# Scores over 64 rotary dimensions, with keys made per head and two key chunks at a time on the row halves of TensorE

### What is the reference?

```python
B, S, D, L, C = 4, 512, 512, 1601, 128      # as the inputs have them
H, K, D_CQ, R = 16, 128, 384, 64
xn    = layernorm(x)
q_hk  = (xn @ Wq.T).reshape(B, S, H, K)
q_big = rope(einsum('bshk,hkq->bshq', q_hk, w_kc_q))        # 384 wide
kv_r  = rope(ctx)                                           # 128 wide
q_r   = einsum('bshq,hqr->bhsr', q_big, W_qr)               # 64 wide
k_r   = einsum('bld,hdr->bhlr', kv_r, W_kr)                 # 64 wide
attn  = softmax(einsum('bhsr,bhlr->bhsl', q_r, k_r))
ctx_c = einsum('bhsl,bld->bhsd', attn, kv_r)
x     = x + (einsum('bhsd,hkd->bshk', ctx_c, w_kc_kv).reshape(B, S, H * K)) @ Wo.T
x     = x + ffn(layernorm(x))                               # 8 experts, top 2 by a router
```

### What was edited?

The query product runs with the 384 x 64 matrix W_qr given twice side by side, so that the 64-wide query stands in rows 0 to 63 and again in rows 64 to 127. The keys of each head are computed, two copies in the same way (`keys`, 4 chunks of three matmuls, with a high and a low part taken by ScalarE and VectorE). The scores contract over 64 rows: chunk 2cp on the rows 0 to 63, chunk 2cp + 1 on the rows 64 to 127, issued by turns. The maximum is taken of two chunks in one instruction. G, its scratch in HBM and its folding are gone. The keys of the next head go through `item_bank` at four places of a head. To make room, the exponentials have one buffer instead of two, staging buffers lie over others, the rotary table of the keys is loaded again for each batch, and the residual is loaded straight into `x1`.

```diff
-CHUNKS = [(c * CH, min(CH, L + 1 - c * CH), min(CH, L - c * CH)) for c in range(4)]
+CHUNKS = [(0, 402, 402), (402, 402, 402), (804, 400, 398), (1202, 400, 399)]
+MAX_KEYS = (402, 399)
+KEYS_AT = [(0, 1), (0, 3), (2, 1), (3, 1)]
...
-    e32 = [sb(f"e32_{p}", [P, L + 1]) for p in (0, 1)]
+    e32 = sb("e32", [P, LK])
...
+            def keys(n, p, c, bank):
+                if c == 0:
+                    pe.wait_ge(wk_lo, n + 1)
+                lo, width, _ = CHUNKS[c]
+                split_product(bank[:, 0:width], [w[:] for w in wk[p]], [k[:, lo:lo + width] for k in kvT],
+                              True, True).then_inc(kr_ready, 1)
+            def keys_between(n, p, c):
+                if c == 0:
+                    pe.wait_ge(qc_lo, n)
+                elif c == 1:
+                    pe.wait_ge(kr_lo, n * 4 + 1)
+                else:
+                    pe.wait_ge(rope_mult, n * 3 + c)
+                keys(n, p, c, item_bank)
...
-            def scores(at, t, c):
-                lo, width, _ = CHUNKS[c]
-                if t == 0 and c == 0:
+            def scores(at, t, cp):
+                if t == 0 and cp == 0:
                     pe.wait_ge(qc_lo, at.n + 1)
+                    pe.wait_ge(kr_lo, at.n * 4 + 4)
                 if t > 0 or at.h != 0:
-                    pe.wait_ge(exp_done, at.n * 16 + (4 * t + c - 3))
-                q = [w[:, t * P:(t + 1) * P] for w in qc[at.p]]
-                split_product(score_bank[:, c, 0:width], q, [k[:, lo:lo + width] for k in kvT], True, True).then_inc(scores_ready, 1)
+                    pe.wait_ge(exp_done, at.n * 16 + (4 * t + 2 * cp - 2))
+                for i, (a, k) in enumerate(((0, 0), (1, 0), (0, 1))):
+                    for half in (0, 1):
+                        c = 2 * cp + half
+                        lo, width, _ = CHUNKS[c]
+                        rows = slice(half * R, (half + 1) * R)
+                        mm = nc.tensor.matmul(score_bank[:, c, 0:width], qc[at.p][a][rows, t * P:(t + 1) * P],
+                                              kr[at.p][k][rows, lo:lo + width], start=i == 0, stop=i == 2)
+                        if i == 2:
+                            mm.then_inc(scores_ready, 1)
...
-            def fold_score(n, bank):
-                pe.wait_ge(score_loaded, n * 16 + 16)
-                for m in range(QT):
-                    mm = nc.tensor.matmul(bank[:, m * P:(m + 1) * P], score_in[:, m * P:(m + 1) * P],
-                                          score_in[:, CQ:CQ + C], start=True, stop=True)
-                mm.then_inc(made_g, 1)
...
                     for c in range(4):
-                        if at.has(0):
-                            scores(at, t, c)
+                        if at.has(0) and c % 2 == 0:
+                            scores(at, t, c // 2)
...
                         if t > 0 and at.has(0):
                             turn(n, at.h, t - 1, c, outputs_before(n, t, c, at.has(-1)))
...
+                        if at.has(1) and (t, c) in KEYS_AT:
+                            keys_between(n + 1, 1 - at.p, KEYS_AT.index((t, c)))
                     if t == 0:
...
                         if at.has(1):
+                            pe.wait_ge(kr_lo, n * 4 + 6)
                             chain_a(n + 1)
...
+            def keys_hi(n, p, c, bank):
+                act.wait_ge(kr_ready, n * 4 + (c + 1))
+                lo, width, _ = CHUNKS[c]
+                hi(kr[p][0][:, lo:lo + width], bank[:, 0:width]).then_inc(kr_hi, 1)
...
+            def keys_lo(n, p, c, bank):
+                dve.wait_ge(kr_hi, n * 4 + (c + 1))
+                lo, width, _ = CHUNKS[c]
+                low(kr[p][1][:, lo:lo + width], bank[:, 0:width], kr[p][0][:, lo:lo + width]).then_inc(kr_lo, 1)
...
-                    for c, (_, _, width) in enumerate(CHUNKS):
-                        if at.has(0):
-                            dve.wait_ge(scores_ready, n * 16 + (4 * t + c + 1))
-                            nc.vector.tensor_reduce(mx[:, c:c + 1], score_bank[:, c, 0:width], AX.X, ALU.max).then_inc(max_part, 1)
+                    for c in range(4):
+                        if at.has(0) and c % 2 == 0:
+                            dve.wait_ge(scores_ready, n * 16 + (4 * t + c + 2))
+                            nc.vector.tensor_reduce(mx[:, c:c + 2], score_bank[:, c:c + 2, 0:MAX_KEYS[c // 2]], AX.X, ALU.max).then_inc(max_part, 1)
...
-                so_far = x_next if first else x1
-                nc.vector.scalar_tensor_tensor(x1[:, j, :], out, recip[:, p, j:j + 1], so_far[:, j, :],
+                nc.vector.scalar_tensor_tensor(x1[:, j, :], out, recip[:, p, j:j + 1], x1[:, j, :],
                                                ALU.mult, ALU.add).then_inc(op_done, 1)
```

More of the change, by code:

```diff
@@ L62, in heads_of @@
     for h in (0, 1):
-        step(Place(h, n0 + h, h % 2, first, stored=None if first else b))
+        step(Place(h, n0 + h, h % 2, first, b=b))
     with eng.Fori(1, H // 2 - 1) as i:
@@ L108, in build, with attention @@
                     for name, shape in EARLY.items()]
-            experts(nc, mem, sem, x1_dram, x1_stored, early, kept[0], experts_in, weights_in, proj_w, out)
-def attention(nc, mem, sem, x, kv, w_first, w_fold, w_score, fold_g, fold_o, rope_q, rope_k, x1_dram,
-              x1_stored, expert_inputs):
+            experts(nc, mem, sem, x1_dram, x1_stored, early, kept[0], experts_in, weights_in, proj_w,
+                    everyone(norm_w), out)
+def attention(nc, mem, sem, x, kv, w_first, w_fold, fold_o, rope_q, rope_k, x1_dram, x1_stored,
+              expert_inputs):
@@ L126, in attention @@
     xnT = pair("xnT", [P, KD, S])
-    wq = pair("wq", [P, D])
+    wq_hi = sb("wq_hi", [P, D], F32R)
+    with ExitStack() as shared:
+        wq_in = over(shared, "wq_in", [P, D])
+    wq = (wq_hi, sb("wq_lo", [P, D], F32R))
     wr = pair("wr", [P, 2 * CQ])
+    wr_in = sb("wr_in", [P, 2 * CQ])
+    wk = [pair(f"wk{p}", [P, C]) for p in (0, 1)]
+    wk_in = sb("wk_in", [P, C])
     qk = pair("qk", [P, S])
-    qr = pair("qr", [P, QT, S])
-    x_next = sb("x_next", [P, ST, D])
-    trig_k = sb("trig_k", [P, 2, LT, C // 2])
+    qr_hi = sb("qr_hi", [P, QT, S], F32R)
@@ L133, in attention @@
     cos_q = sb("cos_q", [P, QT, S])
     sin_q = sb("sin_q", [P, QT, S])
-    straight = sb("straight", [P, QT, S])
+    with ExitStack() as shared:
+        x_next = over(shared, "x_next", [P, ST, D])
+        stats = over(shared, "stats", [P, ST, 6])
+        mv = over(shared, "mv", [P, ST, 2])
+        var, std, rstd = (over(shared, name, [P, ST]) for name in ("var", "std", "rstd"))
+    with ExitStack() as shared:
+        straight = over(shared, "straight", [P, QT, S])
+    qr = (qr_hi, sb("qr_lo", [P, QT, S], F32R))
@@ L136, in attention @@
     turned_q = sb("turned_q", [P, QT, S])
-    with ExitStack() as shared:
-        fold_in = shared.enter_context(nc.sbuf_tensor("fold_in", [P, C + D], F32))
-        score_in = shared.enter_context(nc.sbuf_tensor("score_in", [R, CQ + C], F32))
+    kvT = pair("kvT", [P, LK])
+    fold_in = sb("fold_in", [P, C + D])
     xn = [sb(f"xn{p}", [P, D]) for p in (0, 1)]
[L142 to L147, removed]
@@ L148, in attention @@
     kvl = pair("kvl", [P, LT, C])
+    kr = [pair(f"kr{p}", [P, LK]) for p in (0, 1)]
     wo = pair("wo", [P, D])
@@ new lines, in load_inputs, with load_residual, load_query @@
+                sp.dma_start(trig_k[:], rope_k).then_inc(rotary_in, 16)
+            def load_residual(b, first):
+                if not first:
+                    sp.wait_ge(x1_stored, b * 16)
+                sp.dma_start(x1[:], x[bass.ds(b, 1)].rearrange("a (t p) d -> p (a t) d", p=P)).then_inc(x1_loaded, 16)
+            def load_query(h, before):
+                if before is not None:
+                    sp.wait_ge(qa_ready, before)
+                sp.dma_start(wq_in[:], one(w_first, h)[:, 0:D]).then_inc(wq_loaded, 16)
@@ new lines, in load_rotary, with load_keys, load_out @@
+            def load_rotary(h, before):
+                if before is not None:
+                    sp.wait_ge(wr_lo, before)
+                sp.dma_start(wr_in[:], one(w_first, h)[:, D:WK]).then_inc(wr_loaded, 16)
+            def load_keys(h, before):
+                if before is not None:
+                    sp.wait_ge(wk_lo, before)
+                sp.dma_start(wk_in[:], one(w_first, h)[:, WK:WK + C]).then_inc(wk_loaded, 16)
+            def load_out(h, before):
+                sp.wait_ge(wo_lo, before)
+                sp.dma_start(wo_in[:], one(fold_o, h)).then_inc(wo_loaded, 16)
@@ new lines, in load_fold, with store_o, place @@
+            def load_fold(h):
+                if not (isinstance(h, int) and h == 0):
+                    sp.wait_ge(made_o, h)
+                sp.dma_start(fold_in[:], one(w_fold, h)).then_inc(fold_loaded, 16)
+            def store_o(h):
+                sp.wait_ge(copied_o, h + 1)
```

(114 more changed lines are left out.)

142 lines of the change are left out of this document (56 added, 86 removed).

### Where does the old version spend its time?

The page is one execution under the profiler, slowest core; times in us unless marked ns, Lnnn a source line. Parts: engine busy times, 40 slices in busy tenths (PEclk is TensorE's granted clock), DMA queues, the critical chain, the costliest instruction groups (busy, mean ns, idle before and its releaser), DMA issues. The chain is left out here.

```text
span 2876.9 us, 50846 instructions
## 1 busy us (share of the span) xinstructions
PE 2734.5 (95%) x16308; PEld 2344.0 (81%) x16308; DVE 2094.3 (73%) x4258; ACT 1702.7 (59%) x4063; POOL 812.1 (28%) x632
## 2 busy tenths in 40 slices
PE   5999999988999999979999999799999997999997
PEld 4888888877888888858888888588888886788886
DVE  6777777776777777767777777677777776767765
ACT  4666666655666666646666666466666666434443
POOL 2333333322333333123333332233333330111111
PEclk9999999999999999989999999899999999999999
DMA  3111111020000000110100001100000005001000
GB/s 103 39 39 38 38 38 35 26 72 30 27 26 26 26 26 22 44 42 27 32 26 26 26 26 46 39 28 26 26 26 26 26 13 202 20 28 33 29 26 26
DMA packets 58217, 106.08 MB, mean 37 GB/s; under 512 B 6404, under 2 KB 29192, under 8 KB 56456
## 3 DMA queue, kind: packets, MB, share of 16 engines
q1 hardware_dynamic: 54984, 92.26, 10.0%
q0 software_dynamic: 2560, 8.39, 0.9%
q10 hardware_dynamic: 576, 4.19, 0.4%
HBM read 89.09 MB, written 15.73 MB: 36 GB/s over the span
## 5 line engine op out<-in xcount | busy, mean ns | idle before, releaser
L594 ACT ACTIVATE eT_hi<-turn_bank 128x512 fp32r<-128x512 f32 (+1 forms) x1024 | 528.9, 518 | 393.2 <-PE turn_bank L444 373.3
L726 DVE TENSOR_TENSOR eT_lo<-turn_bank,eT_hi 128x512 fp32r<-128x512 f32 (+1 forms) x1024 | 596.0, 583 | 76.4 <-ACT eT_hi L594 76.4
L658 ACT ACTIVATE e<-score_bank,nmax 128x402 f32<-128x402 f32 (+1 forms) x1024 | 595.1, 598 | 91.3 <-DVE nmax L844 84.3
L837 DVE TENSOR_REDUCE mx<-score_bank 128x1 f32<-128x402 f32 (+1 forms) x1024 | 578.5, 566 | 57.6 <-PE score_bank L391 57.6
L444 PE MATMUL turn_bank<-ident,e 128*128 128x128 f32 (+1 forms) x3328 | 547.8, 278 | 15.6 <-DVE eT_lo L726 12.3
L444 PEld LDWEIGHTS turn_bank<-ident,e 128*128 128x128 f32 (+1 forms) x3328 | 395.3, 140 | 147.0 <-issue 67.6
L389 PE MATMUL score_bank<-kvT_hi,qc_hi 128*128 128x402 f32 (+1 forms) x1024 | 420.3, 410 | 8.3 <-DVE qc_lo L726 5.2
L391 PE MATMUL score_bank<-kvT_hi,qc_lo 128*128 128x402 f32 (+1 forms) x1024 | 354.0, 346 | 0.0
L390 PE MATMUL score_bank<-kvT_lo,qc_hi 128*128 128x402 f32 (+1 forms) x1024 | 353.4, 345 | 0.0
L336 POOL TENSOR_TENSOR wo_lo<-wo_in,wo_hi 128x512 fp32r<-128x512 f32 x64 | 83.9, 1311 | 809.2 <-ACT wo_hi L594 809.2
L336 POOL TENSOR_TENSOR qr_lo<-straight,qr_hi 128x512 fp32r<-128x512 f32 x188 | 240.6, 1294 | 249.3 <-ACT qr_hi L594 249.3
(11 more groups left out here) (165 smaller groups left out, 5026.9 us busy)
## 6 DMA issues: line engine op xcount, KB each, us to landing
wq_in<-in_w_first SPq DMA_DIRECT2D x64, 256.0 KB, 2.6
wr_in<-in_w_first SPq DMA_DIRECT2D x64, 192.0 KB, 2.4
wo_in<-wo_scratch SPq DMA_DIRECT2D x48, 256.0 KB, 2.7
wr_in<-g_scratch SPq DMA_DIRECT2D x48, 192.0 KB, 2.4
early_ew<-in_expert_w SPq DMA_DIRECT2D x8, 1024.0 KB, 16.1
fold_in<-in_w_fold SPq DMA_DIRECT2D x16, 320.0 KB, 3.1
x_next<-in_x SPq DMA_DIRECT2D x4, 1024.0 KB, 6.1
wo_scratch<-wo_in SPq DMA_DIRECT2D x16, 256.0 KB, 2.1
```

The source lines that it names most:

```text
L594: return nc.scalar.activation(out, in_, ACT.Copy)
L658: nc.scalar.activation(e32[t % 2][:, lo:lo + width], score_bank[:, c, 0:width], ACT.Exp, bias=nmax[:, at.p, t:t + 1], accum_out=sums[:, at ...
L726: return nc.vector.tensor_tensor(out, full, f32(high), ALU.subtract)
L837: nc.vector.tensor_reduce(mx[:, c:c + 1], score_bank[:, c, 0:width], AX.X, ALU.max).then_inc(max_part, 1)
```

### What were the times without the change?

| what | before |
|---|---|
| time, median of 3 | 2880.53 us |
| span of the profiled execution | 2876.9 us |
| TensorE matmuls, busy | 2734.5 us, 95% |
| TensorE weight loads, busy | 2344.0 us, 81% |
| VectorE, busy | 2094.3 us, 73% |
| ScalarE, busy | 1702.7 us, 59% |
| GpSimd, busy | 812.1 us, 28% |
| score matmuls, mean of one | 345 to 410 ns, 1024 of each of the three kinds |
| an exponential of 128x402, mean, and its sum read-out | 598 ns and 207 ns |
| HBM read / written | 89.09 MB / 15.73 MB |

### Did it help?

Change in run time: +5.3%.

| what | before | after |
|---|---|---|
| time, median | 2880.93 us (4 runs) | 3031.42 us (3030.73 to 3035.25, 4 runs) |
| ratio | | 1.0527, 95% interval 1.0512 to 1.0541 |
| span of the profiled execution | 2876.9 us | 3029.2 us |
| a steady head, folding over (mean of 38 and 39 heads) | 34.66 us | 37.15 us |
| one batch, first scores of the second to first scores of the third | 593.7 us | 636.6 us |

The kernel is slower by 5.3%, about 151 us. The head times in this document are distances between the first score matmuls of two heads on TensorE's timeline; the means leave out batch 0 and the heads at the edges of a batch.

A forecast was written before the change was run, and what follows sets the result against it. TensorE was taken as the bound, busy 197.76 of 200 us; 4.9 us saved on scores, less keys 2.5, form 0.7 and waits 1.2, left 0.5 us a head, 32 over 64 heads: near 2845 us, range 2765 to 2950.

The forecast's parts named there:

- The halves run side by side: Score matmuls on TensorE: the two row halves overlap, so eight pairs cost 8 x 0.63 = 5.0 us a head.
- The way to a slower kernel that the prediction ranked first: Scores: halves do not overlap, the head grows by 2.5 us or more, 3040 us; chance of slower overall 0.32.
- The price of changing the form: Going into and out of half-row form at each pair: 0.7 us a head, estimated from 0.09 us after transposes.
- second way to a slower kernel: Score pairs: halves overlap but each of 16 changes costs 0.2 us, about 2950 us; chance of slower overall 0.32.
- 4.9 us less for the scores: Scores in a head: sixteen chunks at about 9.9 us become eight pairs at 5.0 us.
- TensorE's time for the keys: Key matmuls in each head: four added chunks, 4 x 0.63 = 2.5 us.
- 1.2 us of new waits: TensorE, in a head, waits for VectorE before the third and fourth group and for two exponentials before the next pair.
- VectorE's saving: VectorE in a head: 1 us less in maxima, at about 0.9 us a pair, against 2 us more for low parts.
- Batch 0 and the edges: Batch 0 loses G's folding, about 8 us; each batch's start gains keys, 2 us each, 8 us; both guesses.

### Why was the prediction wrong?

The prediction was 2845 us, 36 us faster; the kernel took 3031.42 us, 151 us slower, outside the range up to 2950. In a head of a batch's steady part it expected 0.5 us less, and the head grew by 2.5 us, from 34.66 to 37.15. In what follows a pair is the six score matmuls of two key chunks, issued by turns to the two row halves, and a change of form is TensorE's step between matmuls on all 128 rows and matmuls on a half.

**The main cause.** It is the keys that are made for every head. With the keys of one head used for all 16 of a batch, so that no others are made, the changed kernel took 2882.12 us, 0.9995 times the kernel before. Of the loss, about a third is the key matmuls (with them alone put back 2929.67 us, 1.6% above the kernel before), and about two thirds, 3.7%, is what follows them: every key chunk must be rounded by ScalarE and reduced by VectorE out of the one bank through which the query chain runs too, and TensorE waits for that at four places of a head, 1.6 us in all. The other half of the story is that the row halves, which should have paid for the keys, brought nothing: without the keys the head took 34.67 us, against 34.66 before.

**The halves run side by side: right.** Two score matmuls on the two row halves start within one slot of 0.18 us, where one full-height matmul took 0.18. The Trainium skill, "TensorE: Matmul & The Clock Gate", Part 3, says that matmuls on different row groups run at the same time; the trace agrees. The way to a slower kernel that the prediction ranked first, no overlap and 3040 us, came near the measured time by luck, and not by its mechanism.

**The price of changing the form: mis-sized.** The prediction took 5.0 us a head for eight pairs and 0.7 for going in and out, 5.7 in all; the 0.7 was extrapolated from the 0.09 us that a score matmul lost after transposes. Measured, a pair takes 0.75 us, and neighbours lose 0.06 to 0.23 each; against 8 x 0.54 = 4.3 us at bare pace this is about 2.6 us of form changes, 6.9 us in all, so 1.2 us a head more than predicted. The Trainium skill, "TensorEngine Tiling (Array Packing)", section Key Properties, says that changing the tiling mode drains TensorE. The 0.75 us of a half-row pair against the 0.54 of three slots fits this, though no run here shows that it is a drain. The prediction had this as its second way to a slower kernel, at 0.2 us for each of 16 changes, and 2.6 us over 16 is 0.16, so that way came true nearly in full. It was under-priced there too: 4.9 us less for the scores, 2.5 for keys, 3.2 for the changes and the prediction's own 1.2 of waits make 2.0 us more a head, about 3010 us and not 2950.

**TensorE's time for the keys: right in size.** Predicted 2.5 us a head, measured 2.8 in place, the difference being again the form of the pair that follows.

**The waits for the keys: the step that failed most.** The prediction allowed 1.2 us of new waits, and looked for them in VectorE's load and in the exponentials that must end before a pair. It counted the keys' four low parts as 2 us of VectorE's time, and put at nothing what TensorE waits for them. Read from TensorE's starts (a stretch's mean less what the same stretch takes where nothing is waited for) its waits are about 3.1 us a head against 1.1 before, so 2.0 new ones. 1.6 of them are waits for the keys' low parts: with the key matmuls in place and their high and low parts left out, the head took 35.51 us, 1.64 less than with them. A key chunk's way from the end of its matmuls through ScalarE and VectorE to the next matmul into the same bank took 1.4 to 1.9 us, of which about 1.2 is the way itself and the rest other work that stands ahead of it. VectorE's amount of work was not the matter: with the maxima cut short, which relieves VectorE of 26 us in each 200, the changed kernel came down by 0.8% only, the kernel before by 1.0%, and the waits for keys stayed. Of the waits that the prediction did name there are some 0.4 us, not 1.2, for low parts of the transposed exponentials, most of them ahead of the projection; waits of the scores for an exponential are 6.9 us in the whole kernel by the profile's count.

**The transposes: a term that was not in the sum.** A tile's 13 transposes came as 4, 4, 4 and 1 between score chunks and now come as 8 and 5. Where no form changes and nothing is waited for they take 0.79 us (in the kernel with scores on all rows) and 0.52 us (in the one with the key matmuls alone), against 0.72 and 0.44 before, some 0.6 us a head. With the 1.2 us for the form and the 0.8 by which new waits passed 1.2, this is 2.6 of the 3.0 us between the predicted and the measured head; the rest is in small terms.

**VectorE's saving was also added up wrong, with little effect.** Sixteen maxima of 0.568 us less eight of the prediction's 0.9 are 1.9 us, not 1; eight measured 0.99, so 1.2 us were saved.

**What the halves gave.** In the changed kernel's own order, with the scores on all 128 rows instead, the time was 3072.9 us, 1.3% more. The halves save TensorE 1.8 us a head net of form changes, and 0.8 of them arrived in the head's time; the rest went into waits, 0.9 us of it into those for the keys.

**Batch 0 and the edges: small errors both.** The folding of G was worth about 26 us, not 8, and the edges cost 16 to 20, not 8.

**What stays open.** The trip of the keys through ScalarE might be shortened without new memory: in two of the four places ScalarE rounds something else first (a rotary weight, a rotated query chunk), 0.73 and 0.54 us in the mean. Putting the keys ahead of these was not tried, nor was a bank of their own for the keys; the score, transpose, context and item banks, eight in all, each have their use. How the missing gain without keys divides exactly between form changes, longer runs of transposes and waits is read from the starts, not from a run of its own, and no kernel without keys was run with full-height scores or with two buffers of exponentials. The traces speak against the single buffer as a cause: without keys, ScalarE's idle time ahead of the exponentials of 402 columns, 62.8 us in the whole kernel, ended with VectorE's maximum.

### What carries over to other kernels?

Here TensorE was busy for 99% of the steady stretch, and taking matmul time out of it did not shorten the kernel by that much: the next limit was the round trip from a matmul through the engines that empty its bank to the next matmul into that bank, and it couldn't be seen in busy shares. A new product inserted into a chain that owns a single PSUM bank is to be priced as matmul plus evacuation plus whatever stands ahead of it in the evacuating queues, at every place where the bank is used next. And a change of the array's form is paid at both ends of every short burst, so half-height matmuls should do better in long bursts, which no run here tried; here a burst was three slots long, and its form cost 2.6 of the 4.4 us a head that the overlap gave.

### What did the runs show of the hardware?

- Two matmuls on the row halves, 64 rows high and 402 columns wide, start every 0.18 us as a pair, as fast as one of 128 rows. The first slot of a burst takes 0.29 us and the last 0.27.
- Work at full height just before such a burst is stretched: thirteen context matmuls by 0.09 us, three key matmuls by 0.10, eight f32 transposes by 0.23.
- Eight f32 transposes in a row, with full-height work behind them, take 0.79 us; four take 0.35 to 0.38.
- The way of a 402-column key chunk out of its bank (0.51 us for the high part on ScalarE, 0.56 to 0.58 for the low part on VectorE) holds the bank for at least 1.2 us with the hand-overs, and for 1.4 to 1.9 with the work that stood ahead of it.
- Matmuls put where TensorE waits cost less than their time: 2.8 us of key matmuls a head cost 0.84 us.
- One maximum over two banks (0.98 to 0.99 us for 804 numbers a row) did better in the pair order than two of 0.57 us, by 1.8% of the whole kernel.
